# Two buffers for loaded sigmoids, loads reordered, first context turns placed later

**Profile.** The page is one execution under the profiler, slowest core; times in us unless marked ns, Lnnn a source line. Parts: engine busy times, 40 slices in busy tenths (PEclk is TensorE's granted clock), DMA queues, the critical chain, the costliest instruction groups (busy, mean ns, idle before and its releaser), DMA issues. The chain is left out here.

```text
span 3575.7 us, 51505 instructions
## 1 busy us (share of the span) xinstructions
PE 3239.0 (91%) x17304; PEld 2769.6 (77%) x17304; DVE 1912.3 (53%) x3294; ACT 1553.6 (43%) x2948; POOL 777.6 (22%) x1136
## 2 busy tenths in 40 slices
PE   7999979999999996998998686997968999999998
PEld 6989878888888885886886465886846777877776
DVE  3245457777777773554888886553753222222221
ACT  3122256666666662333776776563732111111110
POOL 0000066666666660000000200000720000000000
PEclk9999989999999998999999798998978999999999
DMA  6577754445454434554666677444832100011000
GB/s 180 139 240 227 217 169 144 136 147 146 141 147 136 146 97 174 185 191 143 220 224 205 198 252 247 147 165 144 250 135 74 51 18 27 31 36 36 30 24 12
DMA packets 370165, 503.48 MB, mean 141 GB/s; under 512 B 58940, under 2 KB 237420, under 8 KB 366032
## 3 DMA queue, kind: packets, MB, share of 16 engines
q1 hardware_dynamic: 356746, 475.46, 42.4%
q0 software_dynamic: 4480, 16.78, 1.4%
q10 hardware_dynamic: 8720, 8.41, 0.7%
HBM read 292.86 MB, written 174.11 MB: 131 GB/s over the span
## 5 line engine op out<-in xcount | busy, mean ns | idle before, releaser
L2516 DVE SCALAR_TENSOR_TENSOR lf_hT<-lf_hb,lf_hT 128x512 fp32r<-128x512 f32 x128 | 88.6, 692 | 619.9 <-ACT lf_hT L2581 618.4
L2581 ACT ACTIVATE lf_hT<-lf_hb 128x512 fp32r<-128x512 f32 x128 | 76.6, 599 | 686.3 <-PE lf_py L189 638.1
L770 POOL TENSOR_TENSOR at_prob<-at_prob,at_rec 128x308 f32<-128x308 f32 (+1 forms) x256 | 261.6, 1044 | 263.4 <-DVE at_rec L812 262.9
L905 ACT ACTIVATE at_prob<-at_sc,at_nm 128x77 f32<-128x77 f32 (+1 forms) x1024 | 293.6, 383 | 41.3 <-DVE at_nm L799 41.2
L799 DVE TENSOR_REDUCE at_nm<-at_sc 128x4 f32<-128x308 f32 (+1 forms) x256 | 164.6, 685 | 171.9 <-PE at_sc L959 171.8
L918 ACT ACTIVATE at_pT<-at_tp 128x1024 fp32r<-128x1024 f32 x128 | 131.6, 1028 | 201.8 <-PE at_tp L969 201.8
L187 PE MATMUL lf_hb<-lf_xT,lf_w 128*128 128x512 f32 x512 | 204.6, 400 | 0.0
L189 PE MATMUL lf_py<-lf_w,lf_hT 128*128 128x512 f32 x512 | 203.8, 398 | 0.0
L189 PE MATMUL lf_hb<-lf_xT,lf_w 128*128 128x512 f32 x512 | 203.4, 397 | 0.0
L187 PE MATMUL lf_py<-lf_w,lf_hT 128*128 128x512 f32 x512 | 203.4, 397 | 0.0
L188 PE MATMUL lf_py<-lf_w,lf_hT 128*128 128x512 f32 x512 | 203.0, 397 | 0.0
(11 more groups left out here) (324 smaller groups left out, 9515.0 us busy)
## 6 DMA issues: line engine op xcount, KB each, us to landing
at_kr<-k_rows SPq DMA_DIRECT2D x256, 128.0 KB, 2.8
at_qs<-at_qst SPq DMA_DIRECT2D x512, 64.0 KB, 2.0
raw_gate<-pg_stage SPq DMA_DIRECT2D x96, 256.0 KB, 2.0
pu_rg<-raw_gate SPq DMA_DIRECT2D x96, 256.0 KB
raw_up<-pu_stage SPq DMA_DIRECT2D x96, 256.0 KB, 2.1
om_raw<-raw_up SPq DMA_DIRECT2D x48, 512.0 KB, 4.3
dn_raw<-raw_up SPq DMA_DIRECT2D x48, 512.0 KB, 3.8
xn_parts<-pr_xturned SPq DMA_DIRECT2D x32, 512.0 KB, 4.9
```

The costliest lines, as they stand in the source:

```text
L770: ins = pool.tensor_tensor(prob[:, i, :, lo:hi], prob[:, i, :, lo:hi], rec[:, z, g, :].unsqueeze(2).broadcast_to([P, 2 * NTE, hi - lo]), A ...
L905: ins = act.activation(prob[:, i, m, lo:hi], sc[n % 2][:, m, lo:hi], ACT.Exp, bias=nm[:, n % 2, g, m:m + 1])
L2516: dve.scalar_tensor_tensor(hT[:, i, 1, :], hb[i][:], 0.0, hT[:, i, 0, :].bitcast(F32), ALU.max, ALU.subtract).then_inc(h_done, 1)
```

**Starting point.**

| | before |
|---|---|
| time, median of 3 runs | 3578.42 us |
| profiled execution: its time / its span | 3577.34 us / 3575.7 us |
| busy share of the span: PE, DVE, ACT, POOL | 91%, 53%, 43%, 22% |
| first sigmoid of the pass starts | 1964.05 us |
| last reduction of the 48 steps starts (1.22 us long) | 2195.03 us |
| last matmul of the pass starts | 2192.48 us |
| first matmul of the next pass (down) | 2216.8 us |

**Computes.**

```python
# first FFN, act_qdq(x): scale = max|x| / 32767, clip(round(x / scale)) * scale
up = act_qdq(x @ lpbq_dequant(w_up).T)
gate = act_qdq(x @ lpbq_dequant(w_gate).T)
sig = fixed_qdq_u16(jax.nn.sigmoid(gate))
gate = act_qdq(gate * sig)
o = act_qdq(gate * up)           # needs max|gate * up| over all tokens
return o @ lpbq_dequant(w_down).T
# second attention: qp = _proj(q), kp = _proj(k), two linear layers each,
# _proj(x): h = x W1^T + b1; h W2^T + b2
qk = jnp.einsum('bqd,bkd->bqk', qp, kp) * scale + mask
```

**Modification.** The tile of sigmoids gets a third place: even pieces use place 0, odd ones alternate between places 1 and 2, each with a semaphore of its own. The sync queue asks for the sigmoids of an odd piece ahead of the piece's main load and waits for the product four pieces back, not two. On PE the first two context turns come later: turn 0 behind the fold's matmuls and turn 1 behind the Gram product; the copies on ACT move from steps 3 and 9 to steps 9 and 14, the low parts on DVE from steps 4 and 10 to steps 10 and 15.

```diff
--- before.py
+++ after.py
@@ -1442,13 +1442,14 @@
         raw = ph.sb("raw", [P, 2, SC])
         up = ph.sb("up", [P, 2, SC], I16)
         sig = ph.sb("sig", [P, SC])
-        sq = ph.sb("sq", [P, 2, SC], U16)
+        sq = ph.sb("sq", [P, 3, SC], U16)
         prod = ph.sb("prod", [P, 2, SC])
         outp = ph.sb("outp", [P, SC])
         mx = ph.sb("mx", [P, N])
         mx_row = ph.sb("mx_row", [P, 1])
         raw_ready = [ph.sem(f"raw_ready{i}") for i in range(2)]
-        sq_ready, sig_ready, sq_done = ph.sem("sq_ready"), ph.sem("sig_ready"), ph.sem("sq_done")
+        sq_ready = [ph.sem(f"sq_ready{i}") for i in range(2)]
+        sig_ready, sq_done = ph.sem("sig_ready"), ph.sem("sq_done")
         up_ready, prod_done, gate_ready, out_done, max_done = (
             ph.sem(n) for n in ("up_ready", "prod_done", "gate_ready", "out_done", "max_done"))
         spacer = ph.sem("spacer")
@@ -1499,19 +1500,22 @@
             return 2 + i // 2 if i >= 0 and i % 2 == 0 and i // 2 < 2 * (NCH - 1) else None
 
         with nc.Block() as block:
+            def place_of(n):
+                return 1 + n // 2 % 2 if n % 2 else 0
+
             def place(n):
                 return gate[:, n * SC:(n + 1) * SC]
 
             @block.sync
             def _(sp):
                 def load_main(n):
+                    if n % 2:
+                        if n >= 4:
+                            sp.wait_ge(prod_done, n - 3)
+                        sp.dma_start(sq[:, place_of(n), :], part(sq_d, n // SUB, n % SUB)).then_inc(sq_ready[n // 2 % 2], 16)
                     if n >= 2:
                         sp.wait_ge(up_ready, n - 1)
                     sp.dma_start(raw[:, n % 2, :], part(raw_up, n // SUB, n % SUB)).then_inc(raw_ready[n % 2], 16)
-                    if n % 2:
-                        if n >= 2:
-                            sp.wait_ge(prod_done, n - 1)
-                        sp.dma_start(sq[:, 1, :], part(sq_d, n // SUB, n % SUB)).then_inc(sq_ready, 16)
 
                 def load_down(parts, ks):
                     lo, hi = ks
@@ -1598,15 +1602,13 @@
                         for k in range(KD):
                             act.wait_ge(turned, k + 1)
                             act.activation(w2T[:, k, :], rb[k][:], ACT.Copy).then_inc(turned_out, 1)
-                    if n == 3:
-                        context(0)
                     if FOLDED <= n < FOLDED + KD:
                         act.wait_ge(m_full, n - FOLDED + 1)
                         act.activation(m[:, n - FOLDED, :], rb[n - FOLDED][:], ACT.Copy).then_inc(m_out, 1)
                     if n == 9:
                         act.wait_ge(beta_full, 1)
                         act.activation(bsum[:], tb[:, 0:KD], ACT.Copy).then_inc(beta_out, 1)
-                        context(1)
+                        context(0)
                     if 10 <= n < 10 + KD:
                         act.wait_ge(g_full, n - 9)
                         act.activation(graw[:, n - 10, :], rb[n - 10][:], ACT.Copy, scale=SCALE).then_inc(g_out, 1)
@@ -1614,6 +1616,7 @@
                         act.wait_ge(gc_full, 1)
                         act.activation(gcol[:], tb[:, 8:8 + KD], ACT.Copy, scale=SCALE).then_inc(gc_out, 1)
                         act.activation(bb[:], tb[:, 16:17], ACT.Copy, scale=SCALE).then_inc(gc_out, 1)
+                        context(1)
                     if keys_due(n - 1):
                         store_keys(*keys_due(n - 1))
                     if bias_due(n - 1) is not None:
@@ -1639,12 +1642,12 @@
                 def products(n):
                     s = n % 2
                     if s:
-                        dve.wait_ge(sq_ready, 16 * (n // 2) + 16)
+                        dve.wait_ge(sq_ready[n // 2 % 2], 16 * (n // 4) + 16)
                     else:
                         dve.wait_ge(sq_done, n // 2 + 1)
                     if n >= 2:
                         dve.wait_ge(gate_ready, n - 1)
-                    dve.tensor_tensor(prod[:, s, :], place(n), sq[:, s, :], ALU.mult).then_inc(prod_done, 1)
+                    dve.tensor_tensor(prod[:, s, :], place(n), sq[:, place_of(n), :], ALU.mult).then_inc(prod_done, 1)
 
                 def context_low(x):
                     c, lo = x // 2, x % 2 * S
@@ -1671,9 +1674,9 @@
                     outputs(n)
                     if n + 2 < N:
                         products(n + 2)
-                    if n == 4:
+                    if n == 10:
                         context_low(0)
-                    if n == 10:
+                    if n == 15:
                         context_low(1)
                     if context_due(n - 1):
                         context_low(context_due(n - 1))
@@ -1738,7 +1741,6 @@
                     for t in range(KD):
                         ins = pe.transpose(rb[k][:, t * P:(t + 1) * P], w2[:, t, k * P:(k + 1) * P], ident[:])
                     ins.then_inc(turned, 1)
-                turn(0)
                 pe.wait_ge(w1_ready, 16)
                 pe.wait_ge(turned_out, KD)
                 for o in range(KD):
@@ -1750,7 +1752,7 @@
                     for k in range(KD):
                         ins = pe.matmul(tb[:, o:o + 1], w2T[:, k, o * P:(o + 1) * P], b12[:, 0, k:k + 1], start=k == 0, stop=k == KD - 1)
                 ins.then_inc(beta_full, 1)
-                turn(1)
+                turn(0)
                 pe.wait_ge(m_out, KD)
                 for d in range(KD):
                     for o in range(KD):
@@ -1763,6 +1765,7 @@
                 for o in range(KD):
                     ins = pe.matmul(tb[:, 16:17], betas[:, o, :], beta[:, o:o + 1], start=o == 0, stop=o == KD - 1)
                 ins.then_inc(gc_full, 1)
+                turn(1)
                 pe.wait_ge(gram_low, KD)
                 for c in range(NCH):
                     parts = cT[c % 2]
```

**Forecast.** The chain through VectorE's 48 steps was taken to set the largest-output pass's pace. Terms -10.7 - 1.5 + 2.1 gave about -10 us, less 1 to 2 us at the hand-over: -8.5 us, likeliest 3570 us, range 3563 to 3579.

**Outcome.** The kernel needs nearly the same time, 0.33% less.

| | before | after |
|---|---|---|
| median of 16 runs each | 3577.95 us (3565.99 to 3585.25) | 3565.18 us (3562.76 to 3572.51) |
| ratio to before, 95% interval | | 0.9967 (0.9959 to 0.9976) |
| profiled execution: its time / its span | 3577.34 / 3575.7 us | 3570.98 / 3569.3 us |
| first sigmoid of the pass starts | 1964.05 us | 1969.04 us |
| last of the 48 reductions ends | 2196.25 us | 2192.00 us |

The kernel is faster by 0.33% (0.24% to 0.41%), about 11.8 us. In the profiles the pass is 9.24 us shorter and the hand-over to the next pass 0.40 us. The profile after began the pass 4.99 us later; nothing ahead of the pass was changed, so absolute times are shifted by that much and the stretches are compared, not the clock readings.

A forecast was written before the change was run, and what follows sets the result against it.

The forecast's parts named there:

- Later loads asked for a step earlier: Largest-output pass: odd sigmoids requested about one step earlier gain about 80% of VectorE's 13.4 us in eight later waits, 10.7 us.
- The first odd load: Start of the pass: still behind the two weight matrices, it overtakes only one main load; 1.5 us gained.
- The late turn 2: Turn 2 must wait for VectorE's low part of context half 1, so ScalarE's copy comes later; 2.1 us lost.
- The moved turns fall into idle time and gain nothing: The moved context turns fall into TensorE's idle time in the pass and gain nothing.
- 1 to 2 us lost at the hand-over to the next pass: After the pass: 1 to 2 us of gain lost, as the next pass's first loads queue behind the down weights.
- The other side: DMA throughput and TensorE's turns hold the pass, waits only move, late turn 2 costs time: about 3582 us; slower 0.06.

**Why the prediction was right, and where it missed.**

I forecast 3570 us, 8.5 us less; measured were 11.8 us less by the ratio, with the interval from 8.6 to 14.7 us. The main cause is the one that was forecast: VectorE, which sets the pace of the pass (busy 132.87 of the 139 us from 2053 to 2192 us after the change), waits far less for the sigmoids of odd pieces. These waits fell from 23.0 us in 9 to 10.2 us in 2, and the pass (from its first sigmoid to the end of its last reduction) from 232.20 to 222.96 us. With only the three places and the earlier requests, and the turns left where they were, the kernel ran at 0.9950 of the time before (0.9937 to 0.9963), with the moved turns alone at 1.0002 (0.9993 to 1.0011).

**Later loads asked for a step earlier: 80% of 13.4 us, 10.7 us. Right.** After step 16 the pass gained 10.3 us: the eight later waits, 13.4 us, shrank to one of 2.08 us, and 1.65 us came back as a wait for ScalarE, which had itself waited 2.05 us for a turn on TensorE, as the prediction allowed for.

The cause lies in the order and not in the buffers: with the order changed and the one buffer kept, the kernel ran at 0.9962 (0.9949 to 0.9975) and its pass took 219.01 us; with three places and the old order it ran at 0.9996 (0.9987 to 1.0005) and waited for sigmoids 22.0 us. The prediction spoke only of asking earlier, and did not say that the places add nothing. For piece 19 the request before went out 6.6 us after its buffer had come free and 2.35 us ahead of VectorE's need, and took 5.1 us; asked for ahead of the main load it goes out 6.6 us ahead. The Trainium skill, "DMA: Bandwidth & Descriptors", section "Queues, rings and completion order", says that each DMA engine consumes descriptors in ring order, though a later one may finish its write before an earlier one. By that, sigmoids asked for behind a 512 KB main load are taken up behind it. In the first steps the trace agrees, and they land in that order too: before, the operation that waited for the sigmoids started at 1976.98 us, behind the one that waited for the main load at 1976.29 us; after, at 1980.44 us, ahead of 1981.78 us.

**The first odd load: 1.5 us. Right.** Its wait fell from 9.62 to 8.08 us; the two weight matrices still stand ahead of it. In the four other kernels with the new order it was 7.98 to 8.85 us, so the gain is 0.8 to 1.6 us, and that 1.5 us was met so closely is in part chance.

**The late turn 2: a loss of 2.1 us. Right, but not all that the choice of step 15 costs.** The low part of the second context half, put at step 15, holds turn 2, and through it ScalarE's copy and VectorE: VectorE's wait at step 16 grew from 1.23 to 3.53 us, by 2.3 us. Against the kernel with the new loads and the old turns, the whole change reaches step 16 of the pass 2.0 us later (84.02 against 81.98 us) and ends the pass 2.4 us later. I had taken the shift of ScalarE's copy against the kernel before, and had not asked what another step would have allowed. With only that low part one step earlier the stall vanished, turn 2 started at 75.4 instead of 78.9 us of the pass, and the pass took 217.52 instead of 222.96 us: 3.5 us of this are gained up to step 16, 2.0 us behind it.

**The moved turns fall into idle time and gain nothing. Nothing else is shown.** Alone they gained nothing that 12 runs can show. With the whole change, but the low part at step 14, the pass took 217.52 us, against 220.60 us with only the three places and the new order and 219.01 us with only the new order. Both have the turns at their old places, and their difference alone is 1.6 us, so a gain of 1.5 to 3.1 us from the moved turns is possible, but one profile of each does not show it. The 3.1 us do not lie ahead of the stall: step 15 comes at 76.50 us of the pass against 76.65 us. They lie in the stall at step 16, 1.24 us, which is gone (GpSimd asks for the context of turn 2 at 71.2 instead of 72.5 us of the pass, and the turn starts at 75.4 instead of 76.9 us), and in smaller waits behind it.

**1 to 2 us lost at the hand-over to the next pass. Wrong.** The gap from the last reduction to the next pass's first matmul was 20.58 us before and 20.18 us after: the last loads of the down weights are asked for when the last key bias is stored, which came earlier with everything else (they went out 1.02 us ahead of the last reduction's end before, 0.86 us after). With the new loads and the old turns the gap was 20.92 us; only with the order alone did it grow clearly, to 22.45 us, and why is not shown.

**The other side, that the DMA engines are at their limit and the waits only move.** It did not come. From step 16 to the last reduction the DMA engines moved 272 GB/s after (2053 to 2192 us) against 253 GB/s before (2047 to 2196 us), at a busy share of 0.81 against 0.79, and 276 GB/s at 0.82 in the shortest pass.

What stays open: the kernel with the new loads and the old turns measured 0.9950, about 18 us less, while its pass is only 11.6 us shorter; the interval reaches down to 13 us. Its profiled execution, 3566.28 us, is 11.1 us below that of the kernel before, as its pass says; the median of its five runs is 3562.63 us. The eight profiles began the pass anywhere between 1958.35 and 1969.80 us with the same code ahead of it, and from the next pass's first matmul to the end they took 1356.8 to 1360.4 us. So differences of several us lie outside the pass, and I did not trace them.

**What to carry to other kernels.**

The sync queue here issued its loads in program order, so each load was delayed by the waits of those ahead of it. In such a case compare the time of the request with the time at which the buffer came free. Here the buffer had been free for 6.6 us; reordering the requests gained the time, and another buffer alone bought nothing. When an operation is postponed on one engine, look for who is released by it two engines on: one step earlier for one low part, at the hand-over from VectorE to TensorE to ScalarE, turned a pass of 222.96 us into one of 217.52 us, while moving the copy ahead of it two steps earlier as well made ScalarE wait 8.24 us for TensorE and gained nothing (224.51 us).

**What was not expected of the hardware.**

Some of VectorE's operations took up to twice their time while GpSimd worked on its Gram product. Before the change, product L1647 took 2.29 and 2.06 us at 2024.63 and 2033.74 us, against a median of 1.22 us. The kernel before, timeline around the second of them:

```profile
2032.69 2.02 POOL L1713 TENSOR_TENSOR om_rout<-om_rout,om_gcol 128x512 f32<-128x512 f32 x1
2033.74 2.06 DVE L1647 TENSOR_TENSOR om_prod<-qf_gate,om_sq 128x1024 f32<-128x1024 int16 x1
...
2034.78 1.49 POOL L1716 CAST qf_wd<-om_rout 128x512 fp32r<-128x512 f32 x1
...
2036.35 1.27 POOL L1718 TENSOR_TENSOR qf_wd<-om_rout,qf_wd 128x512 fp32r<-128x512 f32 x1
2036.85 1.31 DVE L1637 TENSOR_SCALAR om_sq<-om_sig 128x1024 uint16<-128x1024 f32 x1
```

The Trainium skill, "GPSIMD Engine Reference", section "1. Specifications", says that GpSimd shares its SBUF interfaces with VectorE, with contention for VectorE's instructions in a 2-port mode or with two SBUF inputs. For two inputs these rows agree: the two gate products lost 1.1 and 0.8 us, and the output products at 2023.39 and 2032.18 us, which took 1.32 and 1.64 us, 0.1 and 0.4 us. The rounding of a sigmoid has one SBUF input and yet took 1.33 and 1.31 us, at 2017.40 and 2036.85 us, against a median of 0.68 us; no run here shows in which mode it ran. Not every overlap costs VectorE time: the gate product at 2015.13 us took 1.22 us beside a GpSimd cast. Moving operations by steps also changes which of them meet: after the change an output product took 2.06 us at step 10, where it took 1.21 us before.
